# Reversed rows of an inverse transform: a difference on VectorE, or two products on TensorE

## The diff under test

The reversing matrix is stored beside its negative. The instruction that forms `DF` is gone, and so are its buffers; `SC` has two buffers. The turn is two products added up in one PSUM bank: the reversing matrix times the first half of `SC`, and its negative times the second half. The turn waits for `SC` itself, and VectorE's first write of a buffer of `SC` waits for the turn of two steps before.

```diff
-        D["rev"] = sb("rev2", [G, G])[:, :]
+        D["rev"] = sb("rev2", [G, 2, G])[:, :, :]
...
-        self.SC = sb("SC", [G, 2, 2, 256])
-        self.DF = [sb(f"DF{i}", [G, 2, 256]) for i in range(2)]
+        self.SC = [sb(f"SC{i}", [G, 2, 2, 256]) for i in range(2)]
...
     def turn(self, e, t):
         self.wait_bank(e, "turn", t)
-        e.wait_ge(self.S["tdif"], t + 1)
-        e.matmul(self.bank("turn", t), self.D["rev"], self.DF[t % 2].rearrange("p a x -> p (a x)"), start=True, stop=True
-                 ).then_inc(self.S["tmm"], 1)
+        e.wait_ge(self.S["rows"], 2 * t + 2)
+        for c in range(2):
+            ins = e.matmul(self.bank("turn", t), self.D["rev"][:, c, :], self.SC[t % 2][:, :, c, :], start=c == 0, stop=c == 1)
+        ins.then_inc(self.S["tmm"], 1)
...
     def whole(self, v, t):
...
         v.wait_ge(S["spun"], 2 * t + 2)
+        if t >= 2:
+            v.wait_ge(S["tmm"], t - 1)
...
         v.wait_ge(S["rows"], 2 * t + 2)
-        if t >= 2:
-            v.wait_ge(S["tmm"], t - 1)
-        v.tensor_tensor(self.DF[t % 2][:, :, :], self.SC[:, :, 0, :], self.SC[:, :, 1, :], ALU.subtract).then_inc(S["tdif"], 1)
-        ch.tick(v.tensor_tensor(self.NT[:, :, :], self.SC[:, :, 0, :], self.SC[:, :, 1, :], ALU.add))
+        ch.tick(v.tensor_tensor(self.NT[:, :, :], self.SC[t % 2][:, :, 0, :], self.SC[t % 2][:, :, 1, :], ALU.add))
...
+    rev = np.eye(G, dtype=np.float32)[::-1]
...
-            ... "c_rev": np.eye(G, dtype=np.float32)[::-1]}
+            ... "c_rev": np.stack([rev, -rev], 1)}
```

More of the change, by code:

```diff
@@ L1261, in sync @@
             e.wait_ge(S["pv"], NB * NT)
-            e.dma_start(self.rev[:, :], D["c_rev"]).then_inc(S["d_u0"], 16)
+            e.dma_start(self.rev[:, :], D["c_rev"][:, 0, :]).then_inc(S["d_u0"], 16)
         elif k == "f_tables":
@@ L1765, in whole @@
         S, ch, q = self.S, self.steps, t % 2
-        sc = self.SC.rearrange("p a c x -> p a (c x)")
+        sc = self.SC[t % 2].rearrange("p a c x -> p a (c x)")
         v.wait_ge(S["spun"], 2 * t + 2)
+        if t >= 2:
+            v.wait_ge(S["tmm"], t - 1)
         for a, kind in ((1, "crossed"), (0, "straight")):
@@ L1868, in sync @@
         e.wait_ge(S["d_o1"], 32 * 3 + 96)
-INVERSE_SIGNALS = "yc idft half gh spun eo bf fixed rows tdif tmm turned kept d_rn0 d_rn1 d_o0 d_o1".split()
+INVERSE_SIGNALS = "yc idft half gh spun eo bf fixed rows tmm turned kept d_rn0 d_rn1 d_o0 d_o1".split()
 def program(nc, x, ln1_w, ln1_b, w_qkv, b_qkv, rpb, w_proj, b_proj, ln2_w, ln2_b, w_fc1, b_fc1, w_fc2, b_fc2,
@@ L1988, in shape_constants @@
     ar[0, 3:6, 0, 1, 0, 1] = 1
+    rev = np.eye(G, dtype=np.float32)[::-1]
     msk = np.array([[1.0 if J < 8 >> i else 0.0 for J in range(8)] for i in range(4)], np.float32)
     return {"c_id": np.eye(128, dtype=np.float32), "c_fwd": fwd, "c_vdft": vdft, "c_tw": tw, "c_inv": inv,
-            "c_ar": ar.reshape(2, 6, NCH, 2, 56).transpose(0, 3, 1, 2, 4), "c_msk": msk, "c_rev": np.eye(G, dtype=np.float32)[::-1]}
+            "c_ar": ar.reshape(2, 6, NCH, 2, 56).transpose(0, 3, 1, 2, 4), "c_msk": msk, "c_rev": np.stack([rev, -rev], 1)}
 _INS = ['x', 'L0_conv_ln1_w', 'L0_conv_ln1_b', 'L0_conv_w_qkv', 'L0_conv_b_qkv', 'L0_conv_rpb', 'L0_conv_w_proj', 'L0_conv_b_proj', 'L0_conv_ln2_w', 'L0_conv_ln2_b', 'L0_conv_w_fc1', 'L0_conv_b_fc1', 'L0_conv_w_fc2', 'L0_conv_b_fc2', 'L1_attn_Wq', 'L1_attn_bq', 'L1_attn_Wk', 'L1_attn_bk', 'L1_attn_Wv', 'L1_attn_bv', 'L1_ffn_sigma', 'L1_ffn_phi', 'L1_ffn_M_u', 'L1_ffn_M_phi_plus', 'L1_ffn_M_phi_minus', 'L1_ffn_log_weights', 'L1_ffn_gumbel']
```

## The program it belongs to

```python
Vf = jnp.fft.rfft(phi, n=n, axis=0)
Uf_p = jnp.fft.rfft(u, n=n, axis=1)
U_plus = jnp.fft.irfft(Vf[None, :, :, None] * Uf_p[:, :, None, :], n=n, axis=1)[:, :sl]
...
out = jnp.einsum('btkd,k,kde->bte', U_plus, s, Mpp)
...
t = t + _L1_ffn_ref(_ln_t(t), ...)
```

## The kernel as it stood

| | before |
|---|---|
| median of 3 runs | 1827.38 us (1826.96 to 1833.2) |
| profiled execution, its time | 1826.17 us |
| its span | 1824.9 us |
| TensorE matmul busy | 1696.0 us (93%) |
| VectorE busy | 1352.8 us (74%) |
| ScalarE busy | 1228.7 us (67%) |
| GpSimd busy | 727.5 us (40%) |

### One profiled run, no edit

How to read it: one execution, slowest core, us unless ns; L and a number is a source line. 1 busy time by engine, 2 the same in 40 slices (tenths; PEclk the granted TensorE clock), 3 DMA queues, 4 the chain that set the end, 5 groups by cost and what they waited for, 6 DMA issues and landing times.

```text
span 1824.9 us, 76133 instructions
## 1 busy us (share of the span) xinstructions
PE 1696.0 (93%) x32219; PEld 1355.5 (74%) x32219; DVE 1352.8 (74%) x3789; ACT 1228.7 (67%) x2667; POOL 727.5 (40%) x877
## 2 busy tenths in 40 slices
PE   5999999999999998989899999999999999986887
PEld 3566676666766766888788888888888888874555
DVE  2677778888867765795677777777777777747998
ACT  5788888887877754646677777777777777751221
POOL 6545556555645543130532213333222333104553
PEclk8899999999999997998999999999999999997888
DMA  4422333433233323386322122222212222268763
GB/s 118 116 80 76 106 85 93 110 85 99 75 86 92 85 72 91 110 275 209 118 68 56 37 69 69 63 53 59 64 40 69 68 57 59 58 162 218 221 194 105
DMA packets 266056, 181.12 MB, mean 99 GB/s; under 512 B 39944, under 2 KB 263078, under 8 KB 264218
## 3 DMA queue, kind: packets, MB, share of 16 engines
q1 hardware_dynamic: 257154, 169.07, 33.8%
q10 hardware_dynamic: 7924, 6.02, 1.1%
q0 software_dynamic: 640, 1.16, 0.2%
HBM read 105.65 MB, written 70.63 MB: 97 GB/s over the span
## 4 chain that ended last, share of the span: by engine, by line
PE 63%; DVE 16%; issue 9%; POOL 5%; ACT 4%; DMA 2%; SPq 1%; DVEq 0%; POOLq 0%; ACTq 0%
PE banks L1401 19%; PE banks L1379 10%; PE banks L1382 9%; PE banks L409 6%; DVE zone L610 4%; PE banks L403 3%; PE banks L368 2%; PE banks L358 2%; PE banks L416 2%; PE banks L382 1%; DVE YC L1707 1%; PE banks L1608 1%; PE banks L456 1%; DVE st L597 1%; DVE W L652 1%
## 5 line engine op out<-in xcount | busy, mean ns | idle before, releaser
L1434 DVE COPY Gm<-banks 128x448 f32<-128x448 f32 x896 | 552.8, 639 | 206.9 <-PE banks L1379 126.7
L1420 ACT ACTIVATE Gm<-banks 128x448 f32<-128x448 f32 x896 | 515.2, 628 | 195.3 <-PE banks L1379 149.1
L1401 PE MATMUL banks<-Gm,U 128*32 128x128 f32 x12544 | 514.4, 274 | 9.7 <-POOL U L1479 5.1
L1401 PEld LDWEIGHTS banks<-Gm,U 128*32 128x32 f32 x12544 | 336.6, 110 | 53.0 <-issue 48.1
L1382 PE MATMUL banks<-V,zone 118*32 118x224 bf16 x7040 | 292.3, 259 | 0.0
L872 POOL TENSOR_TENSOR W<-W,mx 128x280 f32<-128x280 f32 x196 | 130.3, 665 | 227.6 <-DVE mx L659 227.4
L1379 PE MATMUL banks<-V,zone 118*128 118x224 bf16 x1824 | 215.4, 261 | 3.2 <-issue 2.7
L1379 PEld LDWEIGHTS banks<-V,zone 118*128 118x128 bf16 x1824 | 157.1, 98 | 49.7 <-issue 41.8
L1382 PEld LDWEIGHTS banks<-V,zone 118*32 118x32 bf16 x7040 | 192.8, 96 | 1.3 <-issue 1.1
L522 ACT ACTIVATE W<-W,mx 128x140 f32<-128x140 f32 x392 | 156.2, 402 | 0.3
L610 DVE TENSOR_SCALAR zone<-XR,zone 112x128 f32<-112x128 f32 x336 | 152.1, 497 | 5.1 <-POOL zone L834 3.2
(11 more groups left out here) (183 smaller groups left out, 2785.4 us busy)
## 6 DMA issues: line engine op xcount, KB each, us to landing
Yd<-YS SPq DMA_DIRECT2D x112, 224.0 KB, 4.4
W<-Vd SPq DMA_DIRECT2D x392, 49.0 KB
UL<-Ud SPq DMA_DIRECT2D x27, 448.0 KB, 4.0
zone<-Yd SPq DMA_DIRECT2D x30, 392.0 KB
YL<-Yd SPq DMA_DIRECT2D x30, 392.0 KB
zone<-Mbf SPq DMA_DIRECT2D x28, 256.0 KB
Vd<-W SPq DMA_DIRECT2D x56, 112.0 KB
T<-XR SPq DMA_DIRECT2D x28, 224.0 KB, 2.6
```

The costliest lines, as they stand in the source:

```text
L1401: ins = e.matmul(p[32 * x:32 * x + 32, :], self.U7[(2 * P + ch) % 3][:, sl, 8 * (3 - q):8 * (3 - q) + 32], self.Gm[:, par, r:r + 2, :], st ...
L1420: e.activation(dst, src, ACT.Copy).then_inc(S["gm_act"], 1)
L1434: v.tensor_copy(dst, src).then_inc(S["gm_dve"], 1)
```

## Forecast, written ahead of the run

The prediction took VectorE to set the pace in the inverse transform, with TensorE on the chain in about five turns. 1827.4 - 9.6 (VectorE) + 4.3 (TensorE) = 1822.1 us, so 1822 us, range 1816 to 1829 us.

## Measured

The kernel needs nearly the same time, 0.47% less.

| | before | after |
|---|---|---|
| median | 1827.38 us (1822.97 to 1838.46, 11 runs) | 1820.33 us (1817.12 to 1825.39, 11 runs) |
| ratio after/before | | 0.9953, 95% interval 0.9934 to 0.9971 |
| profiled execution: time, span | 1826.17 us, 1824.9 us | 1819.44 us, 1818.1 us |
| VectorE busy, instructions | 1352.8 us, 3789 | 1344.2 us, 3773 |
| TensorE matmul busy, records | 1696.0 us, 32219 | 1700.4 us, 32251 |

The kernel became faster by 0.47%: 7.05 us by the medians, 5.3 to 12.1 us by the interval (1827.38 times 0.0029 and 0.0066). The median gain lies just inside 0.5%, and the interval reaches past it.

A forecast was written before the change was run, and what follows sets the result against it.

The forecast's parts named there:

- VectorE sets the pace: Inverse transform: VectorE busy 19.90 us of a 20 us window, TensorE 15.61, with TensorE waiting 3.83 us before a turn.
- 0.60 us per step: Inverse transform, 16 steps: one VectorE instruction removed from each, 0.60 us start to start, at most 9.6 us gained.
- The long difference of every second step hides a wait that the sum will meet: Every second step: the difference's extra 1.1 us is a wait behind GpSimd that passes to the sum, gaining nothing more.
- Five turns on the chain give back 0.86 us each, 4.3 us: Two turns near 1710 to 1722 us and three at the end: added products cost about 0.86 us each, 4.3 us.
- this turn would run at the low clock: Last turn of the inverse transform: no other work beside it, so it runs at the low clock.
- That TensorE would become the pacemaker, with 1836 us: Most steps: low-clock turns add up to 1.7 us, losing 1.1 us in eight steps; 1836 us, no separate chance given.

## Review

### Why the prediction was right in its direction and near in its size

**The main cause.** The kernel is faster because VectorE, which was busy 19.9 of every 20 us in the middle of the inverse transform, has one instruction of 0.60 us less in each step. Ten steps in the middle of the stage took 110.17 us before and 104.53 us after. With the two products kept and the difference formed again, into a buffer that nobody reads, they took 110.57 us, and the kernel took 1829.13 us (ratio to before 1.0007) against 1820.33 us with the change (ratio 0.9953).

**VectorE sets the pace: right from the third to the thirteenth step.** It is busy 19.86 of 20 us there after the change, too, with TensorE at 18.19 us.

**0.60 us per step: right as a size, too often counted.** The prediction took 16 x 0.60 = 9.6 us. The ten steps gave 5.64 us against the kernel before, and 5.99 us against a kernel that was the one before but for the stored matrices: 0.56 to 0.60 us each. From the thirteenth step to the fourteenth it was 0.61 us (6.88 to 6.27). Behind that TensorE sets the pace, as the chain of waits shows (the work that ended last, followed back from the end of the span), and there a shorter VectorE gains only where TensorE waits for it: the chain of before holds two of the last four differences, the thirteenth step's and the last one's, 1.39 us together. Ahead of the third step 0.18 us were gained against before, and 0.8 to 1.0 us against the two other kernels that form the difference. By the profiles of before and after the term is thus 0.18 + 5.64 + 1.39 = 7.2 us, 2.4 us less than predicted.

**The long difference of every second step hides a wait that the sum will meet: right.** The difference took 1.77 us beside GpSimd's instruction and 0.69 us otherwise. After the change the sum took 1.77 us in those steps, with GpSimd's instruction begun 0.03 us before it, and with the difference put back it was the difference that took 1.83 us and the sum 0.68 us. The Trainium skill, page "SBUF — State Buffer", section "Who interferes with whom", says that a VectorE instruction with two SBUF inputs contends with a GpSimd instruction that reads SBUF, and that the order of issue decides which of the two is blocked. This case's rows agree: both instructions read two tensors from SBUF, and the later one ran about 1.1 us longer, here VectorE's. Where VectorE's began first, by 0.05 us, GpSimd's was the long one with 2.29 us.

**Five turns on the chain give back 0.86 us each, 4.3 us: wrong for three of them.** The prediction counted two turns near 1710 to 1722 us, since the chain of waits of before went through TensorE there. In that stretch VectorE was full as well (17.93 of the 18 us from 1710 us on, TensorE 18.00): the chain had picked one of two ways of almost equal length. With only the first of the two products the ten steps took 104.52 us, with both 104.53 us, so there a second product cost nothing. The product went into TensorE's wait before a turn, which was 3.83 us before and 1.81 us after. The third is the last turn of all. It is on neither chain: before, it ended at 1820.85 us, as VectorE began the instruction that reads it (1820.88 us), and after, it ended at 1813.86 us, 0.15 us ahead of its reader (1814.01 us). The remark that this turn would run at the low clock was wrong, too: its four records took 1.93 us, where two had taken 2.00 us before. Not counted was the first turn, which is on the chain of before with 2.00 us at 1668.30 us and on that of after no more.

**The two turns that are on the chain at the end: longer by 2.9 us, not 1.7 us.** From the thirteenth step to the end before took 29.48 us and the changed kernel 31.49 us, 2.0 us more. The chains of the two give it: TensorE's part grew from 17.45 us (1797.69 to 1815.14) to 20.81 us (1788.14 to 1808.95), of which the first turn is 2.06 us (1.64 to 3.70), the second 0.86 us and a longer stretch at the low clock 0.43 us; and two differences of about 0.7 us on the chain fell away. How much of this is the second product's and how much the clock's stays open. The kernel of before with nothing but the stored matrices changed took 30.72 us with one product per turn, and the kernel with two products and the difference put back took 30.59 us, no more. With one product less than in the changed kernel the end took 26.59 us, because there TensorE's clock did not fall either.

**The sum.** Predicted was a gain of 5.3 us; the medians gave 7.05 us. In the profiles the inverse stage itself got shorter by 3.81 us against before, about 7.2 us from VectorE less 3.4 us on TensorE, and by 6.04 us against the kernel with the stored matrices alone changed (176.50 to 170.46). The profile of the changed kernel also begins the stage 2.99 us sooner. That belongs to no part of the change that I could find: over six kernels this start lies between 1647.64 and 1652.63 us, a kernel with the gain has the latest, and larger matrices alone gave a ratio of 1.0007. Whether the true gain is 5.3 us or some us more, these runs can't say. The term for VectorE was too large by the steps that TensorE paces and those at the start, the term for TensorE by three turns that cost nothing, and the two errors went against each other: that the sum came so near is in part luck.

**The rivals.** That TensorE would become the pacemaker, with 1836 us, did not happen. The clock did fall after waits, as this way wanted (0.50 from 1748 to 1750 us, after a wait of 1.81 us), and a turn that ran at the low clock took 3.70 us with two products where it took 2.00 us with one; but up to the thirteenth step that time was made up in the wait of 1.8 us that was left. That the gain came from TensorE's fuller work and a higher clock is refuted: with the same work on TensorE and the difference put back, the gain was zero.

### What to carry to other kernels

Where one engine is busy in 99% of a stretch, an instruction taken from it is worth its distance from start to start to the next one (0.60 us here, not its 0.69 us), in just those steps that it paces; count the steps, and read the last ones apart, since a pipeline's end is often paced by another engine. Work moved to the engine beside it is free as long as it fits into that engine's wait, clock and all. A chain of waits that changes engines for a few steps while the first engine is still full can show a tie and not a price: look whether the first engine has any idle time there.

### What the runs showed of the hardware that I had not expected

After waits of nearly the same length at the same step, 1.84 and 1.77 us, TensorE's granted clock stayed at 1.00 in one kernel and fell to 0.51 in the other. The sixteen records behind the turn took 3.62 us and 5.22 us. These 1.60 us are more than the 0.86 us of the product that was moved.

Two products of 98x512 that add up in one bank cost twice one product, to the hundredth of a microsecond: 1.72 us against 0.86 us on the chain at the full clock.

Which of two instructions on VectorE and GpSimd is the long one turns on a few hundredths of a microsecond. Near 1676 us GpSimd's began 0.04 us first in the changed kernel, and VectorE's took 2.30 us; in the kernel with the first product only VectorE's began 0.05 us first and took 1.21 us, and GpSimd's took 2.29 us instead of 1.26 us. The way from VectorE's instruction to the third step was 1.10 us shorter there, so a difference of that size between two profiles need not be the change's.
